# A graph network's gated layers: the second layer's state on GpSimd, and two buffers for z, its complement and z h

## The diff under test

In the second layer (product 3), the new state and the sum with x are formed by four operations on GpSimd instead of three on VectorE. `z`, `z_off`, `zh` and `h_new` get two buffers each, taken in turn, and the waits on `g_state` reach back two rows instead of one. ScalarE's two sigmoids of z are planned right behind the one of r, ahead of the argument. The plan gets a fourth engine, and with its new durations and order the fixed order of all engines is worked out anew.

```diff
-      "update": 0.95, "keep": 0.95, "tanh": 0.5, "state": 0.95, "y3": 0.5, ...
+      "update": 0.95, "keep": 0.95, "tanh": 0.5, "state": 0.95, "result": 2.7, "y3": 0.5, ...
...
             def update(at):
-                self.gates_free = at if product == 3 else NEVER
+                done.append(at)
+                self.gates_free = max(done) if product == 3 and len(done) == 2 else NEVER
                 self.later(at, "dve", "keep", arg, US["keep"])
 
             def tanh(at):
-                self.later(at, "act", "update", arg, US["update"], update)
-                self.later(at, "act", "tanh", arg, US["tanh"],
-                           lambda at: self.later(at, "dve", "state", arg, US["state"] + 0.45 * (product == 3), state))
+                done.append(at)
+                self.gates_free = max(done) if product == 3 and len(done) == 2 else NEVER
+                self.later(at, "act", "tanh", arg, US["tanh"], lambda at: self.later(at, "dve", "state", arg, US["state"], state)
+                           if product == 2 else self.later(at, "pool", "result", arg, US["result"]))
+
+            done = []
             self.gates_free = NEVER
-            self.later(after, "act", "reset", arg, US["reset"],
+            self.later(after - 0.3, "act", "update", arg, US["update"], update)
+            self.later(after - 0.5, "act", "reset", arg, US["reset"],
                        lambda at: self.later(at, "dve", "argument", arg, US["argument"], tanh))
...
             def update(e):
                 act.wait_ge(g_reset, e + 1)
-                if e:
-                    act.wait_ge(g_state, e)
-                nc.scalar.activation(z[:, :], ps_z, ACT.Sigmoid, ...)
-                nc.scalar.activation(z_off[:, :], ps_z, ACT.Sigmoid, ..., scale=-1.0).then_inc(g_z, 1)
+                if e >= 2:
+                    act.wait_ge(g_state, e - 1)
+                nc.scalar.activation(z[e % 2][:, :], ps_z, ACT.Sigmoid, ...)
+                nc.scalar.activation(z_off[e % 2][:, :], ps_z, ACT.Sigmoid, ..., scale=-1.0).then_inc(g_z, 1)
...
             def keep(e):
+                if e >= 2:
+                    dve.wait_ge(g_state, e - 1)
                 for s, side in enumerate(SIDES):
-                    last = nc.vector.tensor_tensor(packed(zh[side, :]), packed(z[side, :]), piece(old, s), ALU.mult)
-                last.then_inc(g_step, 1)
+                    last = nc.vector.tensor_tensor(packed(zh[e % 2][side, :]), packed(z[e % 2][side, :]), piece(old, s), ALU.mult)
+                last.then_inc(g_keep, 1)
...
+        @block.gpsimd
+        def _(pool):
+            def result(e):
+                row = GATES[e][1]
+                x_row = x1[:, row, :, :].rearrange("p k c -> p (k c)")
+                mine = RESULTS.index(e)
+                pool.wait_ge(g_n, e + 1)
+                pool.wait_ge(g_z, e + 1)
+                nc.gpsimd.tensor_tensor(n[e % 2][:, :], n[e % 2][:, :], z_off[e % 2][:, :], ALU.mult).then_inc(g_result, 1)
+                pool.wait_ge(g_result, 3 * mine + 1)
+                pool.wait_ge(g_keep, KEPT[e])
+                if e >= 2 and GATES[e - 2][0] == 2:
+                    pool.wait_ge(g_back, FIRST_LAYER[e - 2] + 1)
+                    pool.wait_ge(g_halves, HALVES[GATES[e - 2][1]])
+                nc.gpsimd.tensor_tensor(h_new[e % 2][:, :], n[e % 2][:, :], zh[e % 2][:, :], ALU.add).then_inc(g_result, 1)
+                pool.wait_ge(g_result, 3 * mine + 2)
+                nc.gpsimd.tensor_scalar(h_new[e % 2][:, :], h_new[e % 2][:, :], 0.0, None, ALU.max).then_inc(g_result, 1)
+                pool.wait_ge(g_result, 3 * mine + 3)
+                nc.gpsimd.tensor_tensor(x_row, x_row, h_new[e % 2][:, :], ALU.add).then_inc(g_state, 1)
```

More of the change, by code:

```diff
@@ L23 @@
       "back": 0.45, "flush": 0.75, "norm": 3.6, "root": 0.5, "h": 0.8, "turned": 1.5, "reset": 0.5, "argument": 0.95,
-      "update": 0.95, "keep": 0.95, "tanh": 0.5, "state": 0.95, "y3": 0.5, "halves": 1.0, "hop": 0.2, "begin": 9.0}
+      "update": 0.95, "keep": 0.95, "tanh": 0.5, "state": 0.95, "result": 2.7, "y3": 0.5, "halves": 1.0, "hop": 0.2, "begin": 9.0}
 NEVER = 1e9
@@ L38, in __init__ @@
     def __init__(self):
-        self.order = {"pe": [], "dve": [], "act": []}
+        self.order = {"pe": [], "dve": [], "act": [], "pool": []}
         self.uses, self.loads, self.groups, self.gates = [], [], [], []
-        self.free = {"pe": US["begin"], "dve": 0.0, "act": 0.0}
+        self.free = {"pe": US["begin"], "dve": 0.0, "act": 0.0, "pool": 0.0}
         self.bank_free = [0.0] * BANKS
@@ L231, in build @@
     for stage, e in plan.order["dve"]:
-        if stage in ("argument", "keep", "state"):
+        if stage in ("argument", "state"):
             steps += 1
             STEPS_TO[stage, e] = steps
-            steps += stage == "state" and GATES[e][0] == 3
+    KEPT = {e: i + 1 for i, e in enumerate(e for stage, e in plan.order["dve"] if stage == "keep")}
+    RESULTS = [e for stage, e in plan.order["pool"]]
     ctx = ExitStack()
@@ L268, in build @@
         r = sb("r", [P, B // 2])
-        z = sb("z", [P, B // 2])
-        z_off = sb("z_off", [P, B // 2])
-        zh = sb("zh", [P, B // 2])
+        z = [sb(f"z{i}", [P, B // 2]) for i in range(2)]
+        z_off = [sb(f"z_off{i}", [P, B // 2]) for i in range(2)]
+        zh = [sb(f"zh{i}", [P, B // 2]) for i in range(2)]
         n = [sb(f"n{i}", [P, B // 2]) for i in range(2)]
-        h_new = sb("h_new", [P, B // 2])
+        h_new = [sb(f"h_new{i}", [P, B // 2]) for i in range(2)]
         acc = pb("acc", [P, BANKS, B])
@@ L354, in build @@
         g_n = sem("g_n")
+        g_keep = sem("g_keep")
+        g_result = sem("g_result")
         g_state = sem("g_state")
@@ L423, in update @@
                 act.wait_ge(g_reset, e + 1)
-                if e:
-                    act.wait_ge(g_state, e)
-                nc.scalar.activation(z[:, :], ps_z, ACT.Sigmoid, bias=bias[:, layer, 1:2])
-                nc.scalar.activation(z_off[:, :], ps_z, ACT.Sigmoid, bias=bias[:, layer, 2:3], scale=-1.0).then_inc(g_z, 1)
+                if e >= 2:
+                    act.wait_ge(g_state, e - 1)
+                nc.scalar.activation(z[e % 2][:, :], ps_z, ACT.Sigmoid, bias=bias[:, layer, 1:2])
+                nc.scalar.activation(z_off[e % 2][:, :], ps_z, ACT.Sigmoid, bias=bias[:, layer, 2:3], scale=-1.0).then_inc(g_z, 1)
             def tanh(e):
@@ L441, in halves_of_state @@
                 for s, side in enumerate(SIDES):
-                    last = nc.scalar.activation(piece(part[C:, GATES[e][1], :], s), packed(h_new[side, :]), ACT.Relu)
+                    last = nc.scalar.activation(piece(part[C:, GATES[e][1], :], s), packed(h_new[e % 2][side, :]), ACT.Relu)
                 last.then_inc(g_halves, 1)
@@ L610, in keep @@
                     dve.wait_ge(g_halves, HALVES[row])
+                if e >= 2:
+                    dve.wait_ge(g_state, e - 1)
                 for s, side in enumerate(SIDES):
-                    last = nc.vector.tensor_tensor(packed(zh[side, :]), packed(z[side, :]), piece(old, s), ALU.mult)
-                last.then_inc(g_step, 1)
+                    last = nc.vector.tensor_tensor(packed(zh[e % 2][side, :]), packed(z[e % 2][side, :]), piece(old, s), ALU.mult)
+                last.then_inc(g_keep, 1)
             def state(e):
-                product, row = GATES[e]
                 dve.wait_ge(g_n, e + 1)
-                nc.vector.tensor_tensor(n[e % 2][:, :], n[e % 2][:, :], z_off[:, :], ALU.mult).then_inc(g_step, 1)
+                nc.vector.tensor_tensor(n[e % 2][:, :], n[e % 2][:, :], z_off[e % 2][:, :], ALU.mult).then_inc(g_step, 1)
                 dve.wait_ge(g_step, STEPS_TO["state", e])
[L620 to L631, removed]
+                dve.wait_ge(g_keep, KEPT[e])
+                if e >= 2 and GATES[e - 2][0] == 2:
+                    dve.wait_ge(g_back, FIRST_LAYER[e - 2] + 1)
+                    dve.wait_ge(g_halves, HALVES[GATES[e - 2][1]])
+                nc.vector.tensor_tensor(h_new[e % 2][:, :], n[e % 2][:, :], zh[e % 2][:, :], ALU.add).then_inc(g_state, 1)
             for b in range(len(FIRST)):
@@ L650, in _ @@
                     state(arg)
+        @block.gpsimd
[9 more added lines that the diff above has]
+                pool.wait_ge(g_keep, KEPT[e])
+                if e >= 2 and GATES[e - 2][0] == 2:
+                    pool.wait_ge(g_back, FIRST_LAYER[e - 2] + 1)
[5 more added lines that the diff above has]
+                nc.gpsimd.tensor_tensor(x_row, x_row, h_new[e % 2][:, :], ALU.add).then_inc(g_state, 1)
+            for stage, arg in plan.order["pool"]:
+                if stage == "result":
+                    result(arg)
         @block.tensor
@@ L749, in back @@
                 for c in range(KT // 2):
-                    last = nc.tensor.transpose(ps_y3[:, c * P:(c + 1) * P], h_new[:, c * P:(c + 1) * P], ident)
```

(1 more changed line is left out.)

## The computation

```python
h = jnp.maximum(_layernorm(x, axis=-1), 0.0)
x = x + (adj @ h) @ weight                      # product 1
h = jnp.maximum(_layernorm(x, axis=-1), 0.0)
# two layers _ggc, each relu'd; W, wih, whh, bih, bhh are the layer's own
def _ggc(x, adj, W, wih, whh, bih, bhh):
    m = adj @ (x @ W)                           # products 2 and 3
    i_r, i_z, i_n = jnp.split(m @ wih.T + bih, 3, axis=-1)
    h_r, h_z, h_n = jnp.split(x @ whh.T + bhh, 3, axis=-1)
    r = jax.nn.sigmoid(i_r + h_r)
    z = jax.nn.sigmoid(i_z + h_z)
    n = jnp.tanh(i_n + r * h_n)
    return (1.0 - z) * n + z * x
h = jax.nn.relu(_ggc(h, adj, W1, wih1, whh1, bih1, bhh1))
return x + jax.nn.relu(_ggc(h, adj, W2, wih2, whh2, bih2, bhh2))
```

## Where the time went without the edit

| What | Value |
|---|---|
| Median of 3 runs (lowest to highest) | 1469.26 us (1469.21 to 1469.35) |
| The profiled execution: its time, its span | 1473.48 us, 1471.7 us |
| TensorE matmuls (PE), busy | 1420.8 us, 97% |
| VectorE (DVE), busy | 540.5 us, 37% |
| ScalarE (ACT), busy | 104.2 us, 7% |
| GpSimd (POOL), busy | 0.2 us, 4 instructions |
| Flush halves L529 and L538, mean of one | 685 and 692 ns |
| Argument L597, mean of one; L600 in the tail | 483 ns; 420 ns |
| Sigmoids L419, L426, L427 and tanh L431, mean of one | 473, 469, 471 and 508 ns |

### Its profile

The page is one execution under the profiler, slowest core; times in us unless marked ns, Lnnn a source line. Parts: engine busy times, 40 slices in busy tenths (PEclk is TensorE's granted clock), DMA queues, the critical chain, the costliest instruction groups (busy, mean ns, idle before and its releaser), DMA issues.

```text
span 1471.7 us, 16482 instructions
## 1 busy us (share of the span) xinstructions
PE 1420.8 (97%) x6884; PEld 478.9 (33%) x6884; DVE 540.5 (37%) x956; ACT 104.2 (7%) x251; POOL 0.2 (0%) x4
## 2 busy tenths in 40 slices
PE   5889999999999999999999999999999999999985
PEld 1223333333333333333333333333333333333322
DVE  6222122221322322334668532343150414141888
ACT  1000000000000000000031110010010000000133
POOL 0000000000000000000000000000000000000000
PEclk9999999999999999999999999999999999999988
DMA  9999999999999999999899999999999999999930
GB/s 378 422 420 422 420 421 421 395 419 369 410 389 368 388 397 378 367 365 363 298 400 420 421 421 411 405 373 363 406 374 366 410 361 418 357 418 359 414 124 29
DMA packets 78553, 554.25 MB, mean 377 GB/s; under 512 B 8720, under 2 KB 10896, under 8 KB 11408
## 3 DMA queue, kind: packets, MB, share of 16 engines
q1 hardware_dynamic: 78480, 553.20, 93.5%
HBM read 551.07 MB, written 2.10 MB: 376 GB/s over the span
## 4 chain that ended last, share of the span: by engine, by line
PE 90%; DMA 5%; DVE 3%; SPq 1%; issue 1%; DVEq 0%
PE acc L693 53%; PE acc L698 34%; DMA raw<-in_blocks 5%; PE ps L744 1%; PE ps L738 1%; PE ps L740 1%; PE ps L720 1%; PE ps L708 1%; DVE zh L612 1%; DVE part L538 0%; DVE part L529 0%; PE ps L750 0%; SPq L377 0%; DVE n L597 0%; DVE n L618 0%
## 5 line engine op out<-in xcount | busy, mean ns | idle before, releaser
L693 PE MATMUL acc<-raw,y 128*64 128x512 f32 x3584 | 781.2, 593 | 0.6 <-DMA raw<-in_blocks 0.6
L698 PE MATMUL acc<-raw,y 128*64 128x512 f32 x2560 | 578.4, 601 | 22.7 <-DMA raw<-in_blocks 22.7
L693 PEld LDWEIGHTS acc<-raw,y 128*64 128x64 f32 x3584 | 255.3, 137 | 499.5 <-issue 498.6
L698 PEld LDWEIGHTS acc<-raw,y 128*64 128x64 f32 x2560 | 179.0, 138 | 387.5 <-issue 353.1
L529 DVE TENSOR_TENSOR part<-acc,part 64x512 f32<-64x512 f32 x200 | 137.0, 685 | 258.8 <-PE acc L698 244.9
L530 DVE COPY part<-acc 64x512 f32<-64x512 f32 x19 | 13.0, 684 | 339.9 <-PE acc L693 335.0
L538 DVE TENSOR_TENSOR part<-acc,part 64x512 f32<-64x512 f32 x192 | 132.8, 692 | 6.6
L547 DVE TENSOR_TENSOR part<-acc,part 128x512 f32<-128x512 f32 x91 | 62.9, 691 | 171.6 <-PE acc L693 171.4
L404 ACT ACTIVATE st<-st 128x4 f32<-128x4 f32 x16 | 3.3, 205 | 700.0 <-DVE st L581 700.0
L412 ACT COPY mt<-ps 64x256 f32<-64x256 f32 x32 | 11.7, 367 | 377.9 <-PE ps L720 374.6
L738 PE MATMUL ps<-part,consts 128*64 128x256 f32 x64 | 11.1, 423 | 17.5 <-DVE n L600 17.5
(11 more groups left out here) (63 smaller groups left out, 288.7 us busy)
## 6 DMA issues: line engine op xcount, KB each, us to landing
raw<-in_blocks SPq DMA_DIRECT2D x523, 1024.0 KB, 10.3
out_x<-x SPq DMA_DIRECT2D x16, 128.0 KB, 1.7
x<-in_x SPq DMA_DIRECT2D x1, 1024.0 KB, 9.1
x<-in_x SPq DMA_DIRECT2D x1, 512.0 KB, 7.1
x<-in_x SPq DMA_DIRECT2D x1, 384.0 KB, 5.0
consts<-in_consts SPq DMA_DIRECT2D x1, 288.0 KB, 3.0
part<-in_staged SPq DMA_DIRECT2D x1, 262.0 KB, 2.8
x<-in_x SPq DMA_DIRECT2D x1, 128.0 KB, 2.3
```

Of the source, the lines that this page charges most:

```text
L693: last = nc.tensor.matmul(bank[side, :], (y13, y2)[half][:, u["k"], kt, :], moving, start=opens and kt == 0, stop=closes and kt == KT - 1)
L698: last = nc.tensor.matmul(bank[side, :], (y13, y2)[half][:, u["k"], kt, :], moving, start=opens and kt < 2, stop=closes and kt >= KT - 2)
```

## Expected

The prediction took VectorE to space the tail's rows, TensorE being busy until 1389.5 us. Saving 15.7 us over thirteen rows, less 2.1 us behind the last tanh, gave net 13.6 us and 1455.5 us, between 1447.5 and 1462.5 us.

## Measured

The edit saved 0.78% of the run time.

| Kernel | Median, us | Lowest to highest, us | Runs |
|---|---|---|---|
| before | 1469.3 | 1469.21 to 1469.45 | 4 |
| changed | 1457.9 | 1457.47 to 1459.07 | 4 |

The changed kernel takes 0.9922 of the time of before (95% interval 0.9907 to 0.9937), 11.4 us less by the medians. The profiled execution of the changed kernel took 1457.47 us, with a span of 1455.7 us.

A forecast was written before the change was run, and what follows sets the result against it.

The forecast's parts named there:

- The change acts in the tail alone: Whole kernel: TensorE never idles up to 1389.5 us; only the tail, 82.5 us with TensorE working 59.3, can move.
- VectorE paces the rows: Tail: VectorE spaces the second-layer gates; the change takes 1.28 us a row off it and ends z's wait.
- 4.96 us a row before: Tail, first to fourteenth second-layer gates: 64.5 us before the change, 4.96 us a row.
- 3.75 us a row after: Tail rows after the change: VectorE's 3.1 us, some 3.6 with gaps, taken as 3.75 with small waits between engines.
- a danger to GpSimd: Tail: GpSimd, alone or by contention with VectorE, might need 1.5 us an operation; slower was given 0.04.
- forecast saving of 15.7 us: Tail, thirteen rows: 13 x (4.96 - 3.75) = 15.7 us saved.
- The last two steps: End of the tail: steps without a flush, a chain the change leaves as it is; no saving counted.
- 2.1 us more behind the last tanh: Kernel's end: four GpSimd operations at twice VectorE's mean replace three on VectorE, costing 2.1 us more.
- GpSimd fits: Tail rows: GpSimd's four operations fit the row's 3.75 us, 0.94 us each, with results within two rows.
- The price of 6 us a row: Tail, strongest contrary case: GpSimd at 1.5 us an operation paces rows at 6 us, giving 1487.5 us; slower 0.04.
- The forecast of 13.6 us: Whole kernel: net saving, 15.7 us over thirteen rows less 2.1 us behind the last tanh.
- the sum of 1455.5 us: Whole kernel: predicted time after the net saving of 13.6 us, between 1447.5 and 1462.5 us; faster 0.92.

## Looking back

### Why the prediction was right

The main cause of the outcome: in the tail, where sixteen rows of gates follow each other, VectorE paced the rows, and the change took the state's three operations, 3 x 0.425 = 1.28 us a row, off it while two buffers let z run ahead of the state. Rows went from 4.70 to 3.88 us, 10.7 us over thirteen rows, and the kernel from 1469.3 to 1457.9 us. With the state put back on VectorE, and the buffers kept, it took 1468.47 us.

- **The change acts in the tail alone; up to there TensorE never idles.** Right but for the start: in both kernels TensorE idles 27 to 28 us within the first 100 us and is busy without a gap from there to 1389.5 us. The first second-layer gate starts at 1388.97 and 1389.52 us in two profiles of the changed kernel, at 1389.55 and 1389.20 in two of the kernel before.
- **VectorE paces the rows, and z's wait for the state is lifted with it.** Right, and both are needed. With the buffers and early sigmoids kept but the state on VectorE, the kernel took 1468.47 us, 0.9986 of before: VectorE's operations followed each other with gaps of at most 0.15 us, at 4.67 us a row. With GpSimd kept but one buffer each for z, its complement, zh and h_new, it took 1474.61 us, 1.0031 of before, because z waited 2.38 us a row for GpSimd's longer work. Together they give 0.9922.
- **4.96 us a row before, read from one profiled execution.** Too long. That execution took 1473.48 us, 4.2 above the median, with a granted clock of 0.83 from 1400 to 1440 us; in a second one of 1469.47 us, at 1.00 over the thirteen rows, a row took 4.70 us.
- **3.75 us a row after, from 3.1 us of VectorE's work, gaps and small waits.** Too short by 0.13 us. Rows of 3.51 and 4.29 us alternate, because zh (z times the old state, on VectorE), with both operands in SBUF, takes 1.63 us instead of 0.86 when it meets GpSimd's operations. The forecast had such contention only as a danger to GpSimd. With z written to PSUM instead, zh was 0.86 us in every row, rows were 3.52 us, 1.18 less than before, and the kernel took 1453.54 us. The two errors together make the forecast saving of 15.7 us over thirteen rows a measured 10.7.
- **The last two steps, from the fourteenth gates to the last, and the chain behind them stay as they are.** Wrong in the profiled pair, to the good. From the fourteenth gates to the end of the last tanh the kernel before took 13.54 us (second profile) at a mean granted clock of 0.75, the changed one 9.88 us at 1.00, and 11.45 us at 0.71 in its own second profile. With the state put back on VectorE, the stretch took 11.31 us at 1.00. So, as an estimate, some 1.4 of the 3.66 us are shorter steps and the other 2.2 mostly a clock that not every execution has. What the forecast overlooked is that in the first of these steps the state's three operations still stood ahead of the argument on VectorE: at a granted clock of 1.00 in both, that step went from 4.74 to 3.52 us.
- **2.1 us more behind the last tanh.** Near. From its end to the end of the last operation on x it was 1.71 us before and 4.33 after, 2.6 more, of which 1.08 is GpSimd still at the row before (from 1449.23 to 1450.31 us); in the changed kernel's second profile, without that delay, it was 3.47, 1.8 more. With the last row's state on VectorE the kernel took 1455.98 us beside 1458.76, with overlapping intervals.
- **GpSimd fits.** Right, but closely: its four operations have means of 797, 727, 846 and 741 ns, 3.11 us a row, where the forecast allowed 3.75. The price of 6 us a row, by which the kernel would have been slower, did not come.

The accounting of the two profiles (the second of the kernel before, the first of the changed one) adds up: 0.23 us at the first gate, 10.74 in the rows, 3.66 up to the last tanh, less 2.62 behind it, make 12.0 us, which is 1467.7 - 1455.7. The forecast of 13.6 us was the sum of a saving too large by 5.0, one put at nothing that was 3.7, and a cost too small by 0.5. So the mechanism was right, but that the sum of 1455.5 us came within 2.4 us of the measured 1457.9 is partly luck, since errors of 5.0 and 3.7 us cancel. (1469.26 less 13.6 is 1455.7, not 1455.5.)

What stays open: whether the early place of the two sigmoids in the plan is worth anything. With them planned behind the argument, the kernel took 0.993 of the time of before instead of 0.9923, within the intervals, and ScalarE ran them right behind r all the same. Nor was it separated which of the four doubled buffers count.

### What to carry to other kernels

Reckon a row's saving from an execution whose clock is that of the median: rows of a stretch with a granted clock below 1.00 hold time that the change does not own (5.02 to 5.31 us a row at 0.83 here, 4.74 at 1.00). When work goes from VectorE to GpSimd, look at what VectorE does meanwhile with both operands in SBUF, and put one of them in PSUM where it can be: here that gave 0.9883 of the time of before instead of 0.9922. With the last row's state on VectorE and TensorE waiting for the flush itself as well, it was 0.9853; rows were then 3.32 us and TensorE busy all through them, so more relief for VectorE would not shorten them. An engine's relief and the buffers that let its neighbours run ahead gained little or nothing singly (the buffers 0.9986, the relief 1.0031), so test them as a pair.

### What the runs showed of the hardware

- VectorE's operation with two SBUF operands waits for GpSimd's operation. In the changed kernel, one zh of two halves starts at 1403.29 us and ends 1.63 us later, at 1404.92, 0.28 us after the recorded end of GpSimd's product of n and z_off at 1404.64. Alone a half takes 0.42 us; so the second half ran at its own speed from about 0.14 us before that end. The other way round, the same GpSimd product took 0.85 us instead of 0.725 where it began at 1400.37 us, 0.27 us before the end of a zh. With one operand in PSUM zh overlapped GpSimd and a half took 0.42 us. The Trainium skill (SBUF — State Buffer, section "Who interferes with whom") says that a VectorE instruction with two SBUF inputs contends with a GpSimd instruction that reads SBUF, and that whichever issues first holds the port while the other blocks; this case's trace agrees.
- On 128 x 256 float32, GpSimd's two-input operations took 725 ns where nothing disturbed them, 1.7 times VectorE's 425. The Trainium skill (GPSIMD Engine Reference, section 3.1) has 1.96 for 2048 elements a partition; no run here has that size. GpSimd's maximum with a constant, one input, took 846 ns, longer than two inputs.
- A signal that VectorE gives behind its own flush cost 0.24 us of waiting a row; with TensorE waiting for the flush itself, the argument followed the flush within 0.06 us.
